# A graph network's kernel: attributes as a nine-row split product, gathered rows added in transpose mode, weights in a new order

**Trace summary.** The page is one execution under the profiler, slowest core; times in us unless marked ns, Lnnn a source line. Parts: engine busy times, 40 slices in busy tenths (PEclk is TensorE's granted clock), DMA queues, the critical chain, the costliest instruction groups (busy, mean ns, idle before and its releaser), DMA issues. The chain is left out here.

```text
span 3203.7 us, 38998 instructions
## 1 busy us (share of the span) xinstructions
PE 2879.7 (90%) x11833; PEld 1891.1 (59%) x11833; DVE 2020.9 (63%) x5874; ACT 1890.1 (59%) x3346; POOL 1399.3 (44%) x1315
## 2 busy tenths in 40 slices
PE   7879999999999999989999998999676999998562
PEld 4446666666666656567777776777443555554231
DVE  3777777777777753356656664666587556677443
ACT  4445666666666667767766775777455455554222
POOL 0004777775773000034414442442452652764775
PEclk9989999999999999999999999999999999999776
DMA  2232222224554236546656674665675666785332
GB/s 67 70 89 65 72 64 70 66 81 137 159 159 124 70 110 215 184 146 222 220 171 192 207 223 146 198 218 188 198 230 163 178 210 190 230 248 176 103 96 66
DMA packets 460366, 482.04 MB, mean 150 GB/s; under 512 B 45056, under 2 KB 376915, under 8 KB 460154
## 3 DMA queue, kind: packets, MB, share of 16 engines
q1 hardware_dynamic: 412156, 387.39, 38.6%
q0 software_dynamic: 48000, 92.14, 10.7%
HBM read 250.25 MB, written 229.32 MB: 150 GB/s over the span
## 5 line engine op out<-in xcount | busy, mean ns | idle before, releaser
L794 POOL DMA_INDIRECT got<-h_tab,h_idx x400 | 419.5, 1049 | 1019.1 <-DMA h_tab<-new_rows 534.0
L1150 ACT ACTIVATE h_t<-mm,b_s 128x512 f32<-128x512 f32 x784 | 494.6, 687 | 143.1 <-PE mm L929 141.1
L929 PE MATMUL mm<-h_t,w_s 128*128 128x512 f32 x1176 | 541.9, 599 | 0.1
L1519 DVE TENSOR_TENSOR low<-h_t,high 128x1024 fp32r<-128x1024 f32 x196 | 239.0, 1220 | 386.8 <-ACT h_t L1150 386.8
L1148 ACT ACTIVATE high<-mm,b_s 128x512 fp32r<-128x512 f32 x392 | 247.2, 682 | 215.0 <-PE mm L929 214.9
L929 PEld LDWEIGHTS mm<-h_t,w_s 128*128 128x128 f32 x1176 | 218.4, 194 | 228.0 <-issue 223.8
L929 PE MATMUL mm<-high,w_hi 128*128 128x512 f32 (+1 forms) x784 | 345.2, 440 | 0.1
L929 PE MATMUL mm<-high,w_lo 128*128 128x512 f32 (+1 forms) x784 | 307.8, 393 | 0.0
L794 POOL DMA_INDIRECT got<-g_tab,g_idx x200 | 223.6, 1118 | 155.9 <-DMA g_tab<-new_rows 83.0
L1527 DVE SCALAR_TENSOR_TENSOR y_t<-y_t 128x512 f32<-128x512 f32 x294 | 200.2, 683 | 103.8 <-ACT y_t L1163 103.0
L1547 DVE TENSOR_TENSOR_SCAN agg<-keep,agg,pa 128x512 f32<-128x512 bf16 x125 | 159.8, 1278 | 132.6 <-PE pb L919 132.3
(11 more groups left out here) (215 smaller groups left out, 6609.7 us busy)
## 6 DMA issues: line engine op xcount, KB each, us to landing
state_x<-new SPq DMA_DIRECT2D x100, 512.0 KB, 5.1
h_tab<-new_rows SPq DMA_DIRECT2D x100, 512.0 KB, 6.0
state<-state_x SPq DMA_DIRECT2D x100, 512.0 KB
g_tab<-new_rows SPq DMA_DIRECT2D x100, 256.0 KB, 4.6
x_t<-in_x_turned SPq DMA_DIRECT2D x97, 256.0 KB, 4.2
y_tab<-z_rows SPq DMA_DIRECT2D x97, 256.0 KB, 2.4
y_in<-y_tab SPq DMA_DIRECT2D x79, 256.0 KB, 3.7
out_x<-y_in SPq DMA_DIRECT2D x79, 256.0 KB, 2.5
```

The source lines that it names most:

```text
L794: pool.indirect_dma_start(out=to, out_offset=None, in_=table, in_offset=bass.IndirectOffsetOnAxis(ap=index, axis=0)).then_inc(done, 16)
L929: last = pe.matmul(to[:, 0:cols], w, m, start=begin and i == 0, stop=end and i == len(weights) - 1)
L1150: last = act.activation(h_t[q][:, i, 0:c], mm[q][i][:, 0:c], ACT.Tanh, bias=bias[:, i:i + 1])
L1519: dve.tensor_tensor(out=low[q][:, :, 0:c], in0=h_t[q][:, :, 0:c], in1=high[q][:, :, 0:c].bitcast(f32), op=ALU.subtract).then_inc(h_low, 1)
```

**Timings so far.**

| what | us |
|---|---|
| time, median of 3 | 3206.2 (3203.61 to 3206.49) |
| the profiled execution, its own time | 3205.56 |
| span of the trace | 3203.7 |
| TensorE products busy | 2879.7 (90%) |
| VectorE busy | 2020.9 (63%) |
| ScalarE busy | 1890.1 (59%) |
| GpSimd busy | 1399.3 (44%) |
| Tanh into `high` (L1148), 392 of 682 ns | 247.2 |
| Tanh into `h_t` (L1150), 784 of 687 ns | 494.6 |
| gathers of message rows (L794, `g_tab`), 200 of 1118 ns | 223.6 |

**Computes.**

```python
def cheb_layer(h, src, dst, dinv, W, b):              # five of these, tanh between them
    hn = h * dinv[:, None]
    agg = segment_sum(hn[src], dst, num_segments=N)
    return concatenate([h, -(agg * dinv[:, None])], -1) @ W + b

x = layernorm(x + cheb_network(x))
h = x
for i in range(3):                                    # the message layers
    e = edge_attr @ Wl[i] + bl[i]                     # two attributes per edge
    msg = relu(h[src] + e)
    agg = segment_sum(msg, dst, num_segments=N)
    h = (h + agg) @ W[i] + b[i]
    h = where(h >= 0, h, 0.01 * h)
out = layernorm(x + h)
```

**Change tried.**

- The attributes' product gets nine rows: the three rows' high part twice and their low part, against the weights' high, low and high part, as float32r. They are split once at the beginning and stored (`attr_nine`, `wl_nine`); each block's nine rows are loaded and copied by ScalarE into a float32r tile one step ahead (`attr`).
- The gathered rows are added to the bank `pa` with `is_transpose=True` in place of a plain product with the identity.
- At the outset w1 and b1 are loaded and split first, the other weights after them, each with a semaphore of its own; the constants' memsets go behind the splits.
- In `dense`, `high` is one copy of 128x1024 from `h_t`; before, two Tanh readings of the banks made it.
- In a Chebyshev step `scale` goes to the front of the step, and a part counts as inside a phase by any of its sums, products or turns (its weight in the spread).

```diff
@@ -46,7 +46,8 @@
 SPLIT = (L2, L3, L4)
-DENSE_SPLIT = (2, 3)
+SPLIT_FIRST, SPLIT_LATER = (2, 3), (2, 3)
 PLACE = 2.0 ** -14
 assert EP < 1 / PLACE
@@ -111,8 +112,8 @@
         products = [("mm", ph, s - 1, 0), ("new", ph, s - 1, 0)]
         sums = [("in", ph, s)]
-        yield [*(sums + products if ph == L5 else products + sums), ("load_late", ph, s + 1), ("load_res", ph, s - 1),
-               ("scale", ph, s + 1), ("gather", ph, s + 3), ("agg_split", ph, s)]
+        yield [("scale", ph, s + 1), *(sums + products if ph == L5 else products + sums), ("load_late", ph, s + 1), ("load_res", ph, s - 1),
+               ("gather", ph, s + 3), ("agg_split", ph, s)]
         yield [("mm", ph, s - 1, 1), ("new", ph, s - 1, 1), ("back", ph, s - 2), ("rows", ph, s - 2),
                ("norm_slots", ph, s - 2), ("state_split", ph, s + 1), ("load", ph, s + 3), ("store_state", ph, s - 1),
...
@@ -122,7 +123,8 @@
     for s in range(-4, BLOCKS + 2):
         yield [("in", ph, s), ("gather", ph, s + 4), ("load", ph, s + 2), ("load_res", ph, s - 1)]
-        yield [("mm", ph, s - 1, 0), ("new", ph, s - 1, 0), ("load_late", ph, s + 1), ("store_state", ph, s - 1)]
+        yield [("mm", ph, s - 1, 0), ("new", ph, s - 1, 0), ("attr", ph, s + 1), ("load_late", ph, s + 1),
+               ("store_state", ph, s - 1)]
         yield [("back", ph, s - 2), ("rows", ph, s - 2), ("norm_slots", ph, s - 2), ("store_rows", ph, s - 2)]
...
@@ -201,10 +203,11 @@
     prep.setdefault((PREP_COLUMNS - 1, 9), []).append("rows")
     prep[PREP_COLUMNS, 1] = ["cast"]
     prep[PREP_COLUMNS, 4] = ["columns"]
+    prep[PREP_COLUMNS + 1, 4], prep[PREP_COLUMNS + 2, 4], prep[PREP_COLUMNS + 3, 4] = ["attr"], ["split_attr"], ["store_attr"]
     for b in range(BLOCKS):
         prep.setdefault(divmod(10 * PREP_X + 7 * b // 2, 10), []).append(("gather_x", b))
         prep.setdefault(divmod(10 * PREP_X + 7 * b // 2 + 12, 10), []).append(("store_x", b))
-    plan = [("split_x", 0, 0), ("split_x", 0, 1)]
+    plan = [("split_x", 0, 0), ("split_x", 0, 1), ("prep", "weights")]
     for k in range(FIRST):
         for at in range(10):
             plan += dense_slot(k, at // 2, at % 2)
...
@@ -367,7 +374,10 @@
         flat = lambda t: t[:, :, :].rearrange("p j f -> p (j f)")
         own = [scaled[q][:, 0:2, :].rearrange("p a (b f) -> p (a b) f", f=D) for q in range(2)]
-        attr = [new[q][0:3, 1, :] for q in range(2)]
+        attr_f = [new[q][0:9, 1, :] for q in range(2)]
+        attr = [state_hi[q][0:9, 0, :] for q in range(2)]
+        wl_f = z_rows[0][0:9, 0:3, :]
+        wl_t = state_lo[0][0:9, 0, 0:3 * D].rearrange("r (l f) -> r l f", f=D)
         msg = [scaled[q][:, 2:4, :].rearrange("p a b -> p (a b)") for q in range(2)]
         chain_in = [z_t[q][:, :] for q in range(2)]
...
@@ -645,6 +665,15 @@
                     put_ranks(c)
                     if c + 1 < CHUNKS:
                         load_chunk(c + 1)
+                if what == "attr":
+                    sp.dma_start(attr_in_rows, attr_x.rearrange("r (t p) -> t r p", p=SR)).then_inc(attr_rows_in, 16)
+                if what == "store_attr":
+                    sp.wait_ge(attr_split, 2)
+                    for i, (rows, weights) in enumerate(((attr_high, wl_high), (attr_high, wl_low), (attr_low, wl_high))):
+                        at = slice(3 * i, 3 * i + 3)
+                        sp.dma_start(attr_nine[at, :].rearrange("r (t p) -> t r p", p=SR),
+                                     rows.bitcast(f32)).then_inc(nine_out, 16)
+                        sp.dma_start(wl_nine[at, :, :], weights.bitcast(f32)).then_inc(nine_out, 16)
                 if what == "store_x":
                     sp.wait_ge(src_dst_in[c % 2], 16 * 2 * ST * (c // 2 + 1))
                     sp.dma_start(slot_rows(c, src_dst_x, 0), new_rows[c % 2][:, :, :]).then_inc(src_dst_out[c % 2], 16)
@@ -698,7 +727,13 @@
                         sp.wait_ge(back_turned, 2 * number(L5, 0))
                         sp.wait_ge(state_out[q], before(STATE_OUT_AT, n))
-                    sp.dma_start(attr[q], attr_x[:, :].rearrange(
+                        if b == 0:
+                            sp.wait_ge(nine_out, 96)
+                            sp.wait_ge(y_stored[0], 16 * PAIRS)
+                            sp.dma_start(wl_f, wl_nine).then_inc(wl_in, 16)
+                    else:
+                        sp.wait_ge(attr_ready, n - 1 - G1 * BLOCKS)
+                    sp.dma_start(attr_f[q], attr_nine.rearrange(
                         "r (b c) -> b r c", c=SB)[b]).then_inc(attr_in[q], 16)
                 if ph == G1:
                     normed_stored(sp)
@@ -898,8 +933,7 @@
         @block.tensor
         def _(pe):
             pe.wait_ge(ident_set, 1)
-            pe.wait_ge(weights_in, 176)
-            pe.wait_ge(weights_split, 4)
+            pe.wait_ge(weights_split, 1)
             def prep(what, c=None):
                 if what == "flag":
@@ -938,6 +972,11 @@
                 c = tiles * rows
                 outs = 2 if l < 4 else 1
                 f = lambda i: slice(i * P, (i + 1) * P)
+                if (k, l, q) == (0, 1, 0):
+                    pe.wait_ge(w2_in, 48)
+                if (k, l, q) == (0, 2, 0):
+                    pe.wait_ge(weights_split, 4)
+                    pe.wait_ge(weights_in, 96)
                 if l == 0:
                     begun["dense"] = k + 1
                     pe.wait_ge(x_split, 2 * k + q + 1)
...
@@ -1077,7 +1116,7 @@
                 n = number(ph, b)
                 q = n % 2
                 if ph in GIN:
-                    pe.wait_ge(attr_in[q], ATTR_AT[n])
+                    pe.wait_ge(attr_ready, n - G1 * BLOCKS + 1)
                     pe.wait_ge(gin_got_in[n % 4], 16 * ST * len(range(n % 4 + 4 * (-(-(number(G1, 0) - n % 4) // 4)), n + 1, 4)))
                     if ph == G1:
                         pe.wait_ge(own_in[q], OWN_AT[n])
@@ -1091,10 +1130,10 @@
                         wait(pe, chain_made, b - 1)
                         turn(cb, gin_got[n % 4], ST, SR).then_inc(chain_turned, 1)
                     wait(pe, msg_done, n - G1 * BLOCKS)
-                    pe.matmul(pa[:, :], wl_s[:, ph - G1, :], attr[q], start=True, stop=False)
+                    pe.matmul(pa[:, :], wl_t[:, ph - G1, :], attr[q], start=True, stop=False)
                     for j in range(ST):
                         last = pe.matmul(pa[:, j * SR:(j + 1) * SR], gin_got[n % 4][:, j, :],
-                                         ident[:, :], start=False, stop=j == ST - 1)
+                                         ident[:, :], start=False, stop=j == ST - 1, is_transpose=True)
                     last.then_inc(turned, 1)
                     return
                 pe.wait_ge(scale_done, n + 1)
...
@@ -1142,12 +1181,16 @@
                 bias = b2_s if l else b1_s
                 if l == 4:
                     return
+                if (k, l, q) == (0, 1, 0):
+                    act.wait_ge(w2_in, 48)
+                    act.wait_ge(weights_in, 96)
                 act.wait_ge(layer_mm, 8 * k + 2 * l + q + 1)
-                if l + 1 in DENSE_SPLIT:
-                    for i in range(2):
-                        act.activation(high[q][:, i, 0:c], mm[q][i][:, 0:c], ACT.Tanh, bias=bias[:, i:i + 1])
                 for i in range(2):
                     last = act.activation(h_t[q][:, i, 0:c], mm[q][i][:, 0:c], ACT.Tanh, bias=bias[:, i:i + 1])
+                if l + 1 in split_layers(k):
+                    last.then_inc(h_made, 1)
+                    act.wait_ge(h_made, low_count(k, l + 1, q))
+                    last = act.activation(high[q][:, :, 0:c], h_t[q][:, :, 0:c], ACT.Copy)
                 last.then_inc(h_ready, 1)
             def gin(k, sub, q):
...
@@ -1263,6 +1308,18 @@
                     act.activation(chain_rows[q], pb[:, :].rearrange("p (j f) -> p j f", f=D),
                                    ACT.Copy).then_inc(chain_rows_ready, 1)
+            def attr_round(ph, b):
+                n = number(ph, b)
+                q = n % 2
+                if n == number(G1, 0):
+                    act.wait_ge(mm_done, 2 * number(L5, 0))
+                    act.wait_ge(wl_in, 16)
+                    act.activation(wl_t, wl_f, ACT.Copy)
+                act.wait_ge(attr_in[q], ATTR_AT[n])
+                wait(act, turned, n - 1)
+                act.activation(attr[q], attr_f[q], ACT.Copy).then_inc(attr_ready, 1)
             def scale_rows(ph, b):
                 act.wait_ge(scales_made, (ph == G3) * GROUPS + b // 2 + 1)
                 for j in range(ST):
...
@@ -1381,6 +1443,14 @@
                         sort()
                 if what == "runs":
                     runs(c)
+                if what == "split_attr":
+                    dve.wait_ge(attr_rows_in, 16)
+                    for i, (of, high_part, low_part) in enumerate(((attr_in_rows, attr_high, attr_low),
```

(72 more changed lines are left out.)

**After the run.** The kernel now needs 1.8% less time.

| | before | after |
|---|---|---|
| time, median, us | 3206.3 (3203.61 to 3207.45) | 3149.3 (3148.12 to 3150.45) |
| ratio, 95% interval | | 0.9823 [0.9806, 0.984] |
| span of the trace, us | 3203.7 | 3146.3 |
| TensorE products busy, us | 2879.7 | 2797.5 |
| ScalarE busy, us | 1890.1 | 1896.2 |

What follows compares the result with a forecast made beforehand. The prediction took TensorE to set the pace through most of the program and GpSimd's queue in the last message layer. Its terms, 6 + 12 + 45 = 63 us, gave 3143 us, between 3105 and 3180.

Steps and rivals of the forecast that it cites:

- Main cause: First two message layers: TensorE, some 92% filled, sets the pace; less work there was counted as 45 us gained.
- The size of a block's saving: Attributes' product and additions of gathered rows: 2.7 us before, about 1.1 after, some 1.6 us less a block.
- The share that shows: First two message layers, 50 blocks: of 80 us of TensorE work saved, a little over half, 45 us, becomes time.
- The new copy of attributes costs nothing: Message blocks: ScalarE's new copy of the attributes runs a step ahead and costs nothing.
- The outset: Start of the kernel: TensorE's first product waits 14.4 us for weights and their split; first weights ahead give 6 us.
- The early scaling: Chebyshev steps: scaling at the front can shorten 27.8 us of TensorE's waits for scaled rows; 12 us counted.
- The copy for the high part: Dense part: one copy replacing two Tanh readings gives ScalarE some time, but TensorE is full there, so nothing gained.
- G3 gave nothing: Last message layer, 25 blocks: GpSimd's queue of gathers and scatters is full, so no gain counted.

**Why the prediction was right in its total and its main cause, and where its terms were off.**

**Main cause.** In the first two message layers (G1 and G2; L1 to L5 are the Chebyshev layers ahead of them, G3 the last message layer) TensorE was the full engine (407.8 of 430.8 us), and the change took 55.1 us of its work away; that stretch became 40.1 us shorter, of 57 us in all. That TensorE's work sets the pace, and not only a block's path from its gather to its scan (the running sum per target, on VectorE), was shown from both sides: 43.6 us of work put back on TensorE in the same layers, off that path, cost 39.3 us of time, and the transpose mode alone, put into the kernel before, gave 30.2 us, 25.4 of them in that stretch.

**The size of a block's saving was put too high.** For the attributes' product and the additions of gathered rows the prediction counted 2.7 us before and 1.1 after, 1.6 us less per block. The 2.7 was too much. It took the 697 ns of two records (instructions in the trace) of the attributes' product in full, though the second starts while the first runs, and it took means of the whole span, which hold G3 too: there, at a mean granted clock of 0.72, these records were busy for 2.98 us a block, against 2.29 in G1 and G2 at 0.98. One block before (timeline of the trace: start, duration, engine and line):

```profile
2570.49 1.12 PE L1094 MATMUL pa<-new,wl_s 3*128 3x512 f32 x2
...
2571.54 1.16 PE L1096 MATMUL pa<-ident,got 128*128 128x128 f32 x8
...
2572.53 1.02 PE L929 MATMUL mm<-y_t,wg_s 128*128 128x512 f32 x2
```

One block after:

```profile
2557.45 0.50 PE L1133 MATMUL pa<-state_hi,state_lo 9*128 9x512 f32 x1
...
2557.88 0.66 PE L1135 MATMUL pa<-ident,got 128*128 128x128 f32 x4
...
2558.37 1.02 PE L963 MATMUL pc<-res,wg_s 128*128 128x512 f32 x2
```

From start to start the product takes 0.43 us in place of 1.05, and the additions 0.49 in place of 0.99: 0.92 in place of 2.04, so 1.1 us saved, 56 us over 50 blocks, which the busy time bears out (55.1). The 1.1 us counted for the new forms was near the 0.92.

**The share that shows was put too low.** A little over half was counted (45 of 80 us); 40.1 of 55.1 us, 73%, showed. The two errors nearly cancelled, so that 45 came near 40 was luck.

**"The new copy of attributes costs nothing" seems to have missed in these layers.** The only reason given was that the copy runs a step ahead. The transpose mode's work showed almost in full (25.9 us less work, 25.4 us less time, alone in the kernel before), the nine rows' by half: with the plain additions put back into the change, 28.6 us less work than before gave 15.3 us less time, and between two kernels that both have the transpose mode and the old place of the scaling, 26.3 us less work gave 13.5. What is new with the nine rows is a wait that the kernels without them do not have in this size: TensorE's wait, in G1 and G2, until ScalarE has read out the bank `pb`. Before:

```profile
PE pb L919 <- ACT new_rows L1263: 8.1, 12, 1.0
```

After:

```profile
PE pb L953 <- ACT new_rows L1308: 18.3, 22, 1.5
```

It is 8.1 us with the transpose mode alone, 11.0 with the early scaling alone and 18.4 with the nine rows and the plain additions, so most of it comes with the nine rows. ScalarE's copy of the attributes (75 of 613 ns) stands ahead of the reading of `pb` in its queue, and TensorE needs that bank for the next block's turn (the transpose of its rows). That the copy's place is the reason is read from this order and not shown; a kernel with the copy behind the reading of `pb` was not run.

**The outset held.** 6 us were counted for loading and splitting the first weights ahead of the others; the first product starts 6.6 us earlier and 5.3 us are left at the first turn of L1. TensorE has little idle time in the dense stretch between (busy for 1106.3 of 1165.6 us before), so it is handed on. At L4's last store the five traces with the new outset are at 2242.5 to 2245.2 us and the three without at 2252.5 to 2254.1, whether the scaling is early or not. So some 9 us of lead come with the outset and what else these five share (the copy for the high part, the preparation of the nine rows); no run separates these.

**The early scaling was mis-sized.** 12 us were counted from 27.8 us of TensorE's waits for scaled rows. 25.9 of these stood in L5. The waits went to 3.1, but about half of what went (13.3 of 24.7 us) came back as waits for the scan in front of the same turns. L5 became some 5 us shorter: 221.0 to 221.7 us in the five traces with the early scaling, 226.8 to 229.1 in the three without. Up to the end of L4 it gave next to nothing (2244.3 us with it taken out of the change, 2243.9 with it). Alone in the kernel before the early scaling gave nothing that can be measured (3205.6 us, ratio 0.9993 [0.9983, 1.0004]): L5 became 5.2 us shorter, and G1 with G2, where TensorE was full, 5.5 us longer in the one trace. In the whole change L5's 5 us stay; taking the early scaling out of it gave 3156.2 us against 3149.3. Why they are given back in the one and stay in the other is open: in the trace of the scaling alone TensorE's wait for `pb` in G1 and G2 is 2.9 us longer than before and its busy time 2.5 us longer, and the granted clock in the first 36 us of G1 is 0.81 in place of 0.89.

**The copy for the high part gave nothing up to L1, as forecast.** From the first dense result to the first turn of L1 it is 1125.5 us before and 1126.0 after, though ScalarE's group fell from 247.2 to 207.0 us. ScalarE was not what that stretch waits for. No run had this copy alone, and what it does from L1 to L4, where dense pairs run too, is not separated.

**G3 gave nothing, as forecast.** It gained 2 us. GpSimd issues its gathers and scatters mostly one behind the other there, and TensorE's work is free: doubling a product of each block in G3 alone left the time at 3146.1 us (ratio 0.9811 [0.9791, 0.9832], the change itself 0.9823), with TensorE busy for 11 us more at a granted clock of 0.71 in place of 0.65.

The Trainium skill, in "FP8 and Floating Point Precision", section "TensorE Precision Notes", says that a true FP32 product takes four passes through the array. The trace agrees nearly: a plain product over 512 columns is two records and 0.86 us from its start to the next one's (2573.39 to 2574.25 in the trace before), one term of a split product 0.23 us (27.59 to 27.82 in the first dense pair), a ratio of 3.7 with the granted clock at 1.00 in both places.

**What to carry to other kernels.**

Where one engine is full, count its work from start to start of instructions in the timeline of that stretch, not by the mean duration of records that overlap, nor by means over stretches with another clock. Do not expect all of a saving to show: here TensorE filled 95% of the stretch, and 73% of the saved work became time. A gain in one stage can be lost in the next, as L5's 5 us were in one kernel and not in another, so judge it by the whole time. And a small copy that feeds a cheaper product stands in some engine's queue: look at what stands behind it there.

**What the runs showed of the hardware that had not been expected.**

The four additions of 128 gathered rows took 0.49 us in transpose mode against 0.99 us as plain products, half. The Trainium skill, in "TensorE: Matmul & The Clock Gate", section "Terms", calls the transpose mode four times faster for FP32; at 128 columns a tile this trace shows twice.

The nine-row product takes 0.43 us from its start to the next instruction's, though a split term among its like takes 0.23: ahead of the weight load of the additions that follow it the trace shows a gap of 0.25 us, put down to issue:

```profile
2557.87 0.42 PEld L1135 LDWEIGHTS pa<-ident,got 128*128 128x128 f32 x4 [0.25 <-issue]
```
